# A scan-and-attention decoder layer on one core: next batch's scan preparation first, output projection beside the first scan steps

## What was changed

- TensorE's context projection of the next batch moves into the attention part, to units 25 and 27. After the attention, the order is transposes, x projection, first half of compression, both dt projections, second half of compression. The output projection's eight half tiles come after that, at steps -12 to -4 of the next turn.
- The first seven half steps of the scan (steps 0, 1 and 2 and the feed of step 3) move ahead of the attention part, to steps -10 to -1; the other 25 are spread over the 32 units. The keys and first queries are projected at steps -6 to -2.
- The gate of the batch before moves from ahead of the attention part to its units 0 to 4. Its y is first copied by a DMA to a free query buffer, so that y can be written by the new scan.
- The convolution, SiLU and softplus are cut into two halves. The softplus argument's absolute value is taken on ScalarE from the accumulators.
- Reciprocals, their spreading and copying, and the head outputs are made for two units at a time.
- In the last turn the output projection follows the turn instead of standing among its last steps.

```diff
-FIRST, LAST = -4, UNITS + 15
-STEP_FIRST, STEP_LAST = -2, UNITS + 1
-STEP_AT = {STEP_FIRST + j * (STEP_LAST - STEP_FIRST) // (2 * NS - 1): divmod(j, 2) for j in range(2 * NS)}
-HALVES = [UNITS + k for k in (5, 6, 7, 9, 11, 13, 14, 15)]
+FIRST, LAST = -12, UNITS + 7
+EARLY = (-10, -9, -7, -6, -4, -3, -1)
+STEP_LAST = UNITS - 1
+LATE = 2 * NS - len(EARLY)
+STEP_AT = {n: divmod(j, 2) for j, n in enumerate(EARLY)}
+STEP_AT.update({j * STEP_LAST // (LATE - 1): divmod(len(EARLY) + j, 2) for j in range(LATE)})
+assert len(STEP_AT) == 2 * NS
+C_AT = {n + (n < -1): s for n, (s, scanning) in STEP_AT.items() if scanning}
+HALVES = (-12, -11, -10, -9, -7, -6, -5, -4)
...
+INP_AT = (UNITS - 7, UNITS - 5)
...
-            conv = probsT[:, :, :, :].rearrange("p k b q -> p (k b q)").rearrange("p (m l) -> p m l", m=NI)
-            tanh_c, u = dA[0], dA[1]
-            expx, onep, logp = ring0, ring1, dA[0]
+            conv = du
+            u = probsT[:, :, :, :].rearrange("p k b q -> p (k b q)").rearrange("p (m l) -> p m l", m=NI)
+            expx, onep, logp = ring0, ring1, padded[:, :, TAPS - 1:]
+            parked = q_sb[:, 1, :, :]
             c_sb = sb("c_sb", [P, 2, S])
...
+                def park(i):
+                    sp.wait_ge(*scored(i, UNITS))
+                    sp.sem_inc(issued, 1)
+                    sp.wait_ge(*summed(i, 16 * NS))
+                    sp.sem_inc(issued, 1)
+                    sp.dma_start(parked, y[:, :, :]).then_inc(y_parked.sem, 16)
...
+                        if g == 1 and not first:
+                            sp.wait_ge(*gated(i - 1, 1))
+                            sp.sem_inc(issued, 1)
...
                 def values(i, n):
                     g, qt, a = unit(n)
                     pe.wait_ge(*pt_evac(i, pt_first[n] + len(blocks(n))))
 
-                    pe.wait_ge(*(out_ready(i, n) if n else out_ready.before(i, UNITS)))
+                    p, at = n // 2, P * a
+                    if a == 0:
+                        pe.wait_ge(*(out_ready(i, p) if p else out_ready.before(i, TWOS)))
                     if n == 0:
                         pe.wait_ge(*v_evac(i, 1))
                     for kt in range(qt + 1):
                         for e in range(2):
-                            last = mm(AV[VD * e:VD * (e + 1), 0:P], v_sb[:, kt, VD * g:VD * (g + 1)],
+                            last = mm(AV[VD * e:VD * (e + 1), at:at + P], v_sb[:, kt, VD * g:VD * (g + 1)],
                                       probsT[:, n % 2, e * (qt + 1) + kt, :], start=kt == 0, stop=kt == qt)
                     last.then_inc(av_done.sem, 1)
...
                 def next_batch(i, n, b):
-                    if n in (UNITS, UNITS + 1):
-                        context_proj(i, b, n - UNITS)
+                    if n in INP_AT:
+                        context_proj(i, b, INP_AT.index(n))
                     if n == UNITS + 2:
                         stream_transposed(i, b)
-                    if n in (UNITS + 3, UNITS + 4):
-                        compress(i, b, n - UNITS - 3)
-                    if n == UNITS + 8:
+                    if n == UNITS + 3:
+                        if not in_turn(i):
+                            pe.wait_ge(w_loaded[1], NW[1])
                         x_proj(i, b)
-                    if n in (UNITS + 10, UNITS + 12):
-                        dt_proj(i, b, (n - UNITS - 10) // 2)
+                    if n == UNITS + 4:
+                        compress(i, b, 0)
+                    if n in (UNITS + 5, UNITS + 6):
+                        dt_proj(i, b, n - UNITS - 5)
+                    if n == UNITS + 7:
+                        compress(i, b, 1)
...
                 def front(i, n, first):
-                    if n == FIRST:
+                    if n in HALVES and not first:
+                        half_tile(i - 1, HALVES.index(n), False)
+                    if n == -8:
...
-                    if n == FIRST + 2:
+                    if n == -3:
...
-                    if n == FIRST + 3:
+                    if n == -2:
                         project_nope(i, 0)
                         project_nope(i, 1)
...
                             transpose_probs(i, n - 2, (0,))
                         if 3 <= n <= UNITS + 2:
                             values(i, n - 3)
-                        if scanning:
-                            pe.wait_ge(*fed(i, s + 1))
-                            spread(NS + s).then_inc(c_spread.sem, 1)
+                        if n in C_AT:
+                            pe.wait_ge(*fed(i, C_AT[n] + 1))
+                            spread(NS + C_AT[n]).then_inc(c_spread.sem, 1)
                         if 2 <= n <= UNITS + 1:
                             transpose_probs(i, n - 2, (1,))
-                        if n in (0, 1) and not first:
-                            stream_out(i, (2 * n, 2 * n + 1))
+                        if n in (3, 4) and not first:
+                            stream_out(i, (2 * n - 6, 2 * n - 5))
...
-                def inv_copy(i, n):
-                    act.wait_ge(*inv_spread(i, n + 1))
-                    if n >= 2:
-                        act.wait_ge(*out_ready(i, n - 1))
-                    copy(rT[:, n % 2, :], tr_bank("inv", n)[:, 0:P]).then_inc(inv_copied.sem, 1)
+                def inv_copy(i, p):
+                    act.wait_ge(*inv_spread(i, p + 1))
+                    if p:
+                        act.wait_ge(*out_ready(i, p))
+                    copy(rT[:, :, :].rearrange("p a q -> p (a q)"), tr_bank("inv", p)[:, 0:2 * P]).then_inc(inv_copied.sem, 1)
...
+                            act.wait_ge(*summed(i, 16 * (NS - 1)))
+                        for e in range(2):
+                            m = 2 * k + e
+                            last = nc.scalar.activation(expx[:, m, :], sc_slot("dt", k)[:, e, :], ACT.Abs, bias=dtb[:, m:m + 1])
+                        last.then_inc(absx_ready.sem, 1)
+                        act.wait_ge(*absx_ready(b, k + 1))
+                        both_m = expx[:, 2 * k:2 * k + 2, :]
+                        nc.scalar.activation(both_m, both_m, ACT.Exp, scale=-1.0).then_inc(expx_ready.sem, 1)
+                        for e in range(2):
+                            m = 2 * k + e
+                            last = nc.scalar.activation(dt[:, m, :], sc_slot("dt", k)[:, e, :], ACT.Identity, bias=dtb[:, m:m + 1])
+                        last.then_inc(dt_evac.sem, 1)
...
+                    if n == -3:
                         act.wait_ge(*v_done(i, 1))
                         copy(v_sb[:, :, :].rearrange("p (a t) c -> p a (t c)", a=2), sc_slot("v", 0)).then_inc(v_evac.sem, 1)
-                        if not first:
-                            gate(i)
-                    if n == FIRST + 3:
+                    if n == -2:
                         nope(i, 0)
                         nope(i, 1)
+                    if n == -9:
+                        act.wait_ge(*u_ready(i, 2))
+                        if not first:
+                            act.wait_ge(*y_parked(i - 1, 16))
+                        for m in range(NI):
+                            last = copy(y[:, m, :], u[:, m, :], dsk[:, m:m + 1])
+                        last.then_inc(y_ready.sem, 1)
...
+                def invert(i, p):
+                    dve.wait_ge(*exp_done(i, 2 * p + 2))
+                    if p >= 2:
+                        dve.wait_ge(*inv_spread(i, p - 1))
+                    V.reciprocal(rinv[:, p % 2, :], rsum[:, p % 2, :]).then_inc(inv_ready.sem, 1)
+
+                def head_out(i, p):
+                    g, qt, _ = unit(2 * p)
+                    dve.wait_ge(*av_done(i, 2 * p + 2))
+                    dve.wait_ge(*inv_copied(i, p + 1))
+                    both_heads = AV[:, 0:2 * P].rearrange("p (a q) -> p a q", a=2)
+                    V.tensor_tensor(heads_out[:, 2 * g:2 * g + 2, qt * P:(qt + 1) * P], both_heads, rT[:, :, :], ALU.mult)\
                         .then_inc(out_ready.sem, 1)
...
+                def softplus_max(t, i):
+
                     if in_turn(t):
                         dve.wait_ge(*summed(t, 16 * NS))
-                    V.scalar_tensor_tensor(expx[:, :, :], dt[:, :, :], -1.0, dt[:, :, :], ALU.mult, ALU.min).then_inc(absx_ready.sem, 1)
-
-                def softplus_log(i):
-                    dve.wait_ge(*expx_ready(i, 1))
-                    V.tensor_scalar(onep[:, :, :], expx[:, :, :], 1.0, None, ALU.add).then_inc(onep_ready.sem, 1)
-                    dve.wait_ge(*onep_ready(i, 1))
-                    V.scalar_tensor_tensor(expx[:, :, :], onep[:, :, :], -1.0, expx[:, :, :], ALU.add, ALU.subtract).then_inc(sp_step.sem, 1)
-                    dve.wait_ge(*sp_step(i, 1))
-                    V.scalar_tensor_tensor(dt[:, :, :], dt[:, :, :], 0.0, expx[:, :, :], ALU.max, ALU.subtract).then_inc(sp_step.sem, 1)
+                    for h, (e, one, d) in enumerate(halves(expx, onep, dt)):
+                        dve.wait_ge(*expx_ready(i, h + 1))
```

(141 more changed lines are left out.)

310 lines of the change are left out of this document (142 added, 168 removed).

## What the kernel has to compute

```python
# attention, 16 heads, 4 key/value groups, causal
cq = layer_norm(x @ w_dq, gamma_q); q = cq @ w_uq              # rope on 32 of 128
ckv_kr = x @ w_dkv; kv = layer_norm(ckv_kr[..., :128], gamma_kv) @ w_ukv
attn = softmax(mask(q @ k.T / sqrt(128)))
x = x + (attn @ v) @ w_o
# scan; ctx does not depend on x
c = silu(conv1d(ctx @ in_proj.T, conv_w, taps=4) + conv_b)     # 512 channels
dt_low, Bm, Cm = split(x_proj @ c)
dt = softplus(dt_proj @ dt_low + dt_b)
for t in range(512):                                           # 16 states per channel
    state = state * exp(dt[t] * -exp(A_log)) + (dt[t] * c[t]) * Bm[t]
    y[t] = sum(state * Cm[t])
x = x + (y + D * c) * silu(layer_norm(x))
# feed-forward with 4-bit block-scaled weights
x = x + down(gelu(up(layer_norm(x))))
```

## Where the time went without the edit

| | before |
|---|---|
| time, median of 3 | 1380.66 us (1379.91 to 1382.84) |
| the profiled execution: its own time | 1378.9 us |
| its span | 1376.7 us |
| mean granted TensorE clock | 0.901 |
| TensorE busy | 1085.9 us (79%) |
| VectorE busy | 1010.9 us (73%) |
| ScalarE busy | 751.7 us (55%) |
| GpSimd busy | 472.6 us (34%) |
| VectorE scans, 64 | 285.2 us |
| VectorE feeds, 64 | 145.8 us |
| output projection, 256 products | 113.5 us |

### One profiled run, no edit

One profiled execution on the slowest core, in us unless ns is written; L12 is line 12 of the kernel. 1 busy time (PEld: TensorE's weight loads), 2 busy tenths in 40 slices (PEclk: granted clock), 3 DMA queues, 4 the chain that ended last, 5 costly groups with the idle time before them and its releaser, 6 DMA issues. The chain is left out here.

```text
span 1376.7 us, 16764 instructions
## 1 busy us (share of the span) xinstructions
PE 1085.9 (79%) x5490; PEld 580.8 (42%) x5490; DVE 1010.9 (73%) x1134; ACT 751.7 (55%) x1559; POOL 472.6 (34%) x184
## 2 busy tenths in 40 slices
PE   5579878896888789688878976888881268899997
PEld 3235444533444454344544533455431134444443
DVE  3588898567888956798897569888799699634334
ACT  3467767437767763667766457677602143444443
POOL 0034454202444540054544204444466244111010
PEclk9579998998999999789999998999895578999999
DMA  8024544400745441064444404545430510202020
GB/s 295 1 61 100 104 100 96 108 0 20 180 88 108 93 114 28 10 161 100 100 93 92 138 8 120 110 96 107 110 94 0 194 62 0 75 18 91 0 91 30
DMA packets 35248, 116.92 MB, mean 85 GB/s; under 512 B 6352, under 2 KB 7120, under 8 KB 25952
## 3 DMA queue, kind: packets, MB, share of 16 engines
q0 software_dynamic: 9216, 67.11, 24.5%
q1 hardware_dynamic: 25952, 48.80, 10.4%
HBM read 36.21 MB, written 8.39 MB: 32 GB/s over the span
## 5 line engine op out<-in xcount | busy, mean ns | idle before, releaser
L1302 POOL TENSOR_TENSOR ring<-ring,c_sb 128x2048 f32<-128x2048 f32 x64 | 289.7, 4527 | 413.4 <-DVE ring L1082 357.7
L1082 DVE TENSOR_TENSOR_SCAN ring<-dA,ring 128x2048 f32<-128x2048 f32 x64 | 285.2, 4456 | 34.7 <-ACT dA L832 34.7
L559 PE MATMUL SC<-k_sb,queries 128*128 128x512 f32 (+3 forms) x512 | 196.8, 496 | 25.2 <-ACT queries L798 15.8
L832 ACT ACTIVATE dA<-dt,A 128x511 f32<-128x511 f32 x256 | 170.4, 721 | 5.4 <-DVE dA L1163 5.4
L596 PE MATMUL AV<-probsT,v_sb 128*64 128x128 f32 x1280 | 102.4, 290 | 86.5 <-DVE heads_out L1064 79.8
L1074 DVE TENSOR_TENSOR ring<-du,BC 128x2048 f32<-128x2048 f32 x64 | 145.8, 2278 | 32.9 <-DMA y<-ring 31.5
L820 ACT ACTIVATE probs<-SC,nmax 128x128 f32<-128x128 f32 (+3 forms) x256 | 132.2, 525 | 59.2 <-DVE nmax L1051 58.9
L798 ACT ACTIVATE probsT<-TR 128x512 f32<-128x512 f32 (+1 forms) x192 | 101.7, 530 | 92.5 <-PE TR L574 91.5
L1504 DVE SCALAR_TENSOR_TENSOR hlo<-hid,hscale,hhi 128x512 f16<-128x512 f32 x64 | 67.2, 1056 | 85.2 <-ACT hhi L1563 85.2
L559 PEld LDWEIGHTS SC<-k_sb,queries 128*128 128x128 f32 x512 | 92.4, 215 | 80.2 <-issue 50.2
L1051 DVE TENSOR_REDUCE nmax<-SC 128x2 f32<-128x256 f32 (+3 forms) x128 | 104.6, 817 | 25.4 <-PE SC L561 24.5
(11 more groups left out here) (190 smaller groups left out, 1809.8 us busy)
## 6 DMA issues: line engine op xcount, KB each, us to landing
y<-ring POOLq DMA_DIRECT2D x64, 1024.0 KB, 7.0
xn<-in_x SPq DMA_DIRECT2D x5, 1024.0 KB, 5.2
zn<-x_scratch SPq DMA_DIRECT2D x5, 1024.0 KB, 7.3
xs<-in_x SPq DMA_DIRECT2D x4, 1024.0 KB, 10.6
queries<-rot SPq DMA_DIRECT2D x64, 64.0 KB, 2.9
x_scratch<-xs SPq DMA_DIRECT2D x4, 1024.0 KB, 5.1
chunk<-in_w_blocks SPq DMA_DIRECT2D x4, 1024.0 KB, 9.9
xres<-x_scratch SPq DMA_DIRECT2D x4, 1024.0 KB, 6.0
```

The source lines that it names most:

```text
L559: mm(o[:, e, 0:keys], q_sb[:, g % 2, 2 * a + e, qt * P:(qt + 1) * P], k_sb[:, g, 0:keys], start=True, stop=False)
L832: last = nc.scalar.activation(dA[s % 2][:, m, 1:S], dt[:, m, 1:S], ACT.Exp, scale=A[:, m, s:s + 1])
L1082: V.tensor_tensor_scan(r, dA[s % 2][:, :, :].rearrange("p m l -> p (m l)"), r, 0.0, ALU.mult, ALU.add)\
L1302: G.tensor_tensor(ring[s % 2][:, :, :], ring[s % 2][:, :, :], c_sb[:, s % 2, :].unsqueeze(1).broadcast_to([P, NI, S]), ALU.mult).then_inc( ...
```

## Timing with the edit

The edit cost 9.0% of the run time.

The changed kernel takes 1506.09 us (median of 4, 1502.32 to 1507.0) against 1380.6 us before: a ratio of 1.0901, 95% interval 1.0878 to 1.0923. It is 9% slower, where 1332 us was predicted. The profiled execution took 1507.0 us, its span is 1505.2.

What follows compares the result with a forecast made beforehand. VectorE and TensorE were both taken as near their limit in the attention part, with TensorE the limit after the change. 1380.7 - 46 - 21 + 13 gave about 1327, plus 5 for queue waits: 1332 us, range 1300 to 1364.

Steps and rivals of the forecast that it cites:

- lets the output projection overlap the first three scan steps: Between turns: preparation goes first, and the output projection, about 28 us per turn, runs beside the first three scan steps.
- The attention part was to save 46 us: Attention part: TensorE becomes the limit, with 10 to 13 us saved in each of four turns, about 46 us.
- Seven of the 32 half steps: Attention part: seven half steps leave it, so VectorE loses about 24 us of work there per turn.
- TensorE gains there 7.2 us and keeps everything else: Attention part: TensorE takes on 7.2 us of context projection, keeps its other work and becomes the limit.
- Pairing: Attention part: pairing reciprocals and head outputs removes half of 128 of each, about 5 us per turn.
- The boundary was to save 21 us: Boundaries between turns: beyond the moved projection, 7 us saved in each of three, part of it from the clock.
- The first turn was to lose 13 us net: First turn, no output projection to overlap: attention starts about 15 us later, shorter preparation gives back 2.
- The way to the slower side: Boundaries: TensorE stands 25 us at each behind a feed awaiting an accumulating DMA; attention saves nothing, 1395 us; chance of slower 0.09.

## Afterwards

### Why the prediction was wrong

**The sign.** A gain of 49 us was forecast, a loss of 125.5 us measured. The work done is nearly the same (TensorE 1085.9 us before, 1087.2 after; VectorE 1010.9 and 1019.8), so nearly the whole loss is waiting. **The main cause is the place of the first seven scan half steps: ahead of the next attention part in every engine's order.** With all 32 half steps beside the units, one each, and with GpSimd's reciprocal root for the gate moved ahead of them as that needs, the kernel took 1433.4 us instead of 1506.1: 72.7 of the 125.5 us, net of what the half steps cost in their new place. The step of the prediction that failed is "lets the output projection overlap the first three scan steps". The overlap hid nothing, by this comparison: in the first turn, which has no output projection, the early half steps made the start 17.5 us longer, close to the 15 that the prediction gave for that turn alone; at the boundaries, where they were to be hidden, they cost 25.4 to 25.8 us each. The prediction counted what could run side by side by its durations, and not the order inside each engine. The output projection uses four accumulator banks. They are freed by VectorE's additions, and those stand behind scans in VectorE's order. TensorE waited 10.59 us for one addition behind scan step 1 and 7.37 us for another behind step 2. VectorE's next feed waited 9.40 us for a spread that stood behind the stalled product. The scan ahead of the first addition had itself waited 5.42 us for decays that on ScalarE stood behind copies of the keys. With the scans gone from there, the same products ran without such a wait, and the boundary fell from 114 to 88 us. How the 25 us divide between these stalls and the scans' own time was not measured by a run.

The Trainium skill, in "PSUM — Partial Sum Buffer", section "Engine vs sequencer instructions", says that the queues of ScalarE, VectorE and GpSimd are strictly first in, first out. The traces agree: VectorE's addition of 0.67 us starts at 348.50, when the scan ahead of it ends.

**The attention part was to save 46 us; it lost 53.** Its terms, one by one:

- Its first units were left out of the sum. After the change the gate of the batch before stands there. From the first to the fourth row maximum the three later turns take 32.4 us instead of 14.9, 17.5 us each. TensorE waits 10.79 us for a copy of C behind ScalarE's gate, and 10.56 us for VectorE's gate product. With the gate moved ahead of the first unit, and GpSimd's reciprocal root for it one scan step earlier, that stretch took 14.1 us, but the whole kernel gained only 16.4 us (1489.7), as boundary and later units grew.
- "Seven of the 32 half steps" leave it. That was counted wrongly. The steps before went from -2 to 33, so 29 of them stood beside units 0 to 31, and 25 do now: four leave, not seven. A half step in units 3 to 31 costs 2.4 us, from the kernel with all half steps beside the units (66.5 us for 28 half steps). Four are some 10 us per turn, not 24 us of VectorE's time. The seven are four feeds and three scans, which at the prediction's own durations make 22.5 us, not 24.
- "TensorE gains there 7.2 us and keeps everything else" was priced rightly, but these 7.2 us were not won elsewhere. The context projection moved alone, in the kernel before, made units 3 to 31 4.8 to 8.7 us longer in the three turns that have it and the boundaries 1.9 to 3.9 us shorter, and the kernel 16 us slower (1395.7 against 1379.6), 6.6 of them in the start. It all but cancels the 10 us above: those units take 140.9, 140.7 and 143.5 us where they took 140.2, 141.4 and 139.7. In the last turn, with no projection to make, they fell from 139.5 to 132.5.

**Pairing was worth about 5 us per turn of VectorE's time and nothing of the kernel's.** By itself, in the kernel before, it gave 1378.8 against 1379.6 us, ratio 0.9990 (0.9973 to 1.0007), though head outputs took 9.0 us less of VectorE over the run and reciprocals 9.2 less. TensorE's wait for them stayed (82.9 us, 79.8 before).

**The boundary was to save 21 us; it lost 56.7.** Besides the early steps, the convolution stood ahead of two head outputs in VectorE's order, and the value products waited 13.4 us. With it one unit later the kernel took 1494.1 us, 12.0 less: mostly the convolution was needed next anyway. Part of the 21 us was to come from the clock. It went the other way: the granted clock of a boundary is 0.82 of full speed after, 0.94 before.

**The first turn was to lose 13 us net; it lost 22.5.** The direction was right. With no half step ahead of the attention part its first maximum starts at 89.9 us, before at 84.9.

**The way to the slower side had the place right, the cause wrong and the price too low.** It had one stall of 25 us at each boundary, behind a feed that waits for an accumulating DMA, a saving of nothing in the attention part and 1395 us. Feeds waited less for that DMA than before, 19.7 us over the run against 31.5; what they waited for were spreads of B on TensorE, 68.7 us. Stalls are there, but with five long waits per turn, 52.7 us between turns 0 and 1, where one was counted, and no term for the first units. The 1395 us were also too low by the prediction's own terms: 1380.7, three stalls of 25 and the first turn's 13, less the boundaries' 21, are about 1448.

**What stays open.** Early steps, gate and convolution together gave 1419.1 us, so 38.5 us above before are left. They lie in units 3 to 31, about 13 us per turn longer than before: 152 to 156 us against 140. In part it is what was measured apart, the context projection (5 to 9 us in three turns) and three half steps more than before between the fourth and the last unit (28 against 25, 7 us at 2.4 each). VectorE's feeds also waited 70.2 us over that run for the accumulating DMA of y, against 31.5 before. Whether that is the cause of what is left, and how the parts add with pairing, was not run. Nor was the order that keeps the seven half steps early but puts each addition ahead of the scan.

### What to carry to other kernels

Before work is put beside other work, write down for each engine what stands in front of the short operation that frees the other's buffer. A long instruction (here a scan of 4.42 us, itself waiting 5.42) ahead of a 0.67 us addition holds the other engine for about the sum (TensorE waited 10.59). A wait is worth less than its length when what stood ahead of it is needed next: 13.4 us gave 4.5 per boundary on average. And compare positions in the order before and after by counting them: half steps between two units cost 2.4 us each, while seven ahead of all of them cost over 25 us per boundary, 3.6 each.

### What the runs showed of the hardware

Operations of VectorE and GpSimd took turns where both read two operands from SBUF. The timelines of the two engines in the changed kernel, VectorE first:

```profile
404.78 2.27 DVE L1089 SCALAR_TENSOR_TENSOR heads_out<-heads_out 128x2048 f32<-128x2048 f32 x1
407.08 6.47 DVE L1095 TENSOR_TENSOR heads_out<-heads_out,queries 128x2048 f32<-128x2048 f32 x1
```

```profile
405.04 6.37 POOL L1363 TENSOR_TENSOR ring<-ring,c_sb 128x2048 f32<-128x2048 f32 x1 [5.19 <-DVE ring L1149]
```

The gate's product took 2.29 us before, with no half step ahead of the attention part, and with the gate ahead of the first unit. Here it ends at 413.55, 2.14 us after GpSimd's multiplication (411.41). That one took 6.37 us instead of 4.53, and it ends 4.36 us after VectorE's operation ahead of it (407.05). The convolution shows it too: 11.43 us here instead of 8.29, and GpSimd's multiplication overlaps its first 3.09 us (273.96 to 277.05). So an order that brings the two together adds 2 to 4 us to an operation. The Trainium skill, in "SBUF — State Buffer", section "SBUF: two separate sides", says that VectorE and GpSimd share a pair of ports under an exclusive lock held for a whole instruction, and that a VectorE operation with two SBUF inputs takes part against a GpSimd operation that reads SBUF; these traces agree.

TensorE's granted clock was lower where it waited more. Between units 0 and 3 of turn 1 it is 0.61 of full speed (9.88 us busy in 32), and 0.73 before (10.54 in 15); over the boundary it is 0.82, before 0.94. The first value products behind the wait of 13.43 us took 1.98 us for 16, at a granted clock of 0.50, the level of 1.2 GHz; without that wait, in the kernel with the convolution one unit later, they took 1.09. The x projection that starts 7.4 us behind the wait's end (293.30) ran at 1.00, 2.4 GHz, in 3.68 us for 8 products.
